# An embedding, RNN and expert kernel: tile work moved to other steps of the recurrence, its products cut into 32-row pieces

## The diff under test

- The products of router, experts, selector and expert bias, which were whole instructions over 128 tokens or 128 hidden columns, are cut by `by_rows` into pieces of 32 output rows. Router, selector and bias operands are padded with zero rows to a depth of 65 or 72 (`COMB`), where they had 64, 24 and 8.
- The transposes keep their form. `turn` is only a name for them; the one of `comb` has 72 columns instead of 24.
- The fillers stand at other half-steps on TensorE, ScalarE and VectorE. The bias product of layer 1 (`start1`) has places of its own, ahead of the input product.

On VectorE the statistics and normalisations, `h2` and the steps that build `comb` move by up to four steps in the same way; these lines are not shown here, nor is the padding of the operands.

```diff
-                    if at == (3, 1):
+                    if at == (6, 0):
                         ac.wait_ge(win_t, t + 1)
                         nc.scalar.copy(winT[0:64, 4, :], win4_ps).then_inc(win_sb, 1)
-                    if at == (4, 0):
+                    if at == (6, 1):
                         nc.scalar.copy(winT[:, 0:2, :], winT_ps[:, 0:2, :]).then_inc(win_sb, 1)
-                    if at == (4, 1):
+                    if at == (7, 0):
                         nc.scalar.copy(winT[:, 2:4, :], winT_ps[:, 2:4, :]).then_inc(win_sb, 1)
-                    if at == (8, 0):
+                    if at == (9, 1):
...
-                    if at in ((5, 0), (5, 1), (6, 1), (7, 1)):
-                        g = ((5, 0), (5, 1), (6, 1), (7, 1)).index(at)
+                    if at in ((3, 1), (4, 1), (5, 0), (5, 1)):
+                        g = ((3, 1), (4, 1), (5, 0), (5, 1)).index(at)
                         if g == 0:
                             ac.wait_ge(u_done, t + 1)
                         nc.scalar.activation(act[:, g, :], u_ps[:, g, :], ACT.Gelu).then_inc(act_done, 1)
-                    if at == (9, 0):
+                    if at == (10, 0):
                         ac.wait_ge(combT_t, t + 1)
                         nc.scalar.copy(combT[:], combT_ps).then_inc(combT_sb, 1)
...
-                    if at in ((10, 0), (10, 1), (11, 1), (12, 1)):
-
-                        g = ((10, 0), (10, 1), (11, 1), (12, 1)).index(at)
+                    if at in ((11, 0), (11, 1), (12, 0), (13, 0)):
+
+                        g = ((11, 0), (11, 1), (12, 0), (13, 0)).index(at)
...
-            def by_tokens(dst, left, right, start, stop):
-
-                for j in range(TOK // 32):
-                    last = mm(dst[32 * j:32 * j + 32], left[:, 32 * j:32 * j + 32], right,
-                              start=start, stop=stop, skip_group_check=True)
+            def by_rows(dst, left, right, start, stop):
+
+                for c in range(0, left.shape[-1], 32):
+                    last = mm(dst[c:c + 32], left[:, c:c + 32], right, start=start, stop=stop, skip_group_check=True)
                 return last
+
+            def turn(dst, left):
+
+                return nc.tensor.transpose(dst, left, id_sb[:])
...
             def input1(j):
 
-                by_columns(pre[1][j % 2], ones2[:], bias1[:], start=True, stop=False)
                 for k in range(KT):
                     by_columns(pre[1][j % 2], hid[0][:, k, BATCH + j * ROWS:BATCH + (j + 1) * ROWS], wih1_sb[:, k, :],
                                start=False, stop=False)
+
+            def start1(j):
+
+                by_columns(pre[1][j % 2], ones2[:], bias1[:], start=True, stop=False)
...
+                if w in (3, 13, 20, 29) and has["l1_new"]:
+                    if isinstance(i, int) and i == 0 and w == 3:
+                        pe.wait_ge(ld_rnn1, 64)
+                    start1((3, 13, 20, 29).index(w))
                 if w in (9, 17, 25) and has["l1_new"]:
-                    if isinstance(i, int) and i == 0 and w == 9:
-                        pe.wait_ge(ld_rnn1, 64)
                     input1(w // 8 - 1)
                 if w in (3, 11, 19) and has["l0"]:
                     input0(w // 8 + 1)
                 if has["a"]:
                     t = i + 1
-                    if w in (5, 6):
-                        if w == 5:
+                    if w in (7, 10, 11):
+                        if w == 7:
                             pe.wait_ge(gathered, 16 * (t + 1))
-                        for f in range(0, 2) if w == 5 else range(2, FT):
+                        for f in {7: (0, 1), 10: (2, 3), 11: (4,)}[w]:
                             rows = min(128, WIN - f * 128)
                             dst = winT_ps[:, f, :] if f < FT - 1 else win4_ps
-                            last = nc.tensor.transpose(dst, window[:, f * 128:f * 128 + rows], id_sb[:])
-                        if f == FT - 1:
+                            last = turn(dst, window[:, f * 128:f * 128 + rows])
+                        if w == 11:
                             last.then_inc(win_t, 1)
-                    if w in (10, 11, 12):
-                        pe.wait_ge(win_sb, 3 * t + min(w - 8, 3))
-                        for f in {10: range(0, 2), 11: range(2, 3), 12: range(3, FT)}[w]:
+                    if w in (15, 16, 18):
+                        for f in {15: (4, 0), 16: (1, 2), 18: (3,)}[w]:
+                            pe.wait_ge(win_sb, 3 * t + {4: 1, 0: 2, 1: 2, 2: 3, 3: 3}[f])
                             rows = min(128, WIN + 1 - f * 128)
-                            last = by_tokens(h_ps, winT[0:rows, f, :], conv_sb[0:rows, f, :], start=(f == 0), stop=(f == FT - 1))
-                        if f == FT - 1:
+                            last = by_rows(h_ps, winT[0:rows, f, :], conv_sb[0:rows, f, :], start=(f == 4), stop=(f == 3))
+                        if w == 18:
                             last.then_inc(conv_done, 1)
-                    if at == (12, 0):
+                    if w == 26:
                         pe.wait_ge(xn_done, t + 1)
-                        nc.tensor.transpose(xT_ps, xn[:], id_sb[:]).then_inc(xT_t, 1)
-                    if at == (14, 1):
+                        turn(xT_ps, xn[:]).then_inc(xT_t, 1)
+                    if w == 30:
                         pe.wait_ge(xT_sb, t + 1)
                         if isinstance(i, int) and i == -1:
                             pe.wait_ge(ld_rnn0, 48)
                         input0(0)
                 if has["f1"]:
                     t = i - 1
-                    if at == (3, 1):
+                    if w == 8:
                         reach(pe, index_done, i - 1)
                         fc(range(0, SUB - 1))
-                    if at == (5, 1):
+                    if w == 12:
                         pe.wait_ge(state_ready[1], 16 * (t + 1))
                         fc((SUB - 1,)).then_inc(fc_done, 1)
-                    if at == (15, 1):
+                    if w == 31:
                         pe.wait_ge(xn2_done, t + 1)
-                        nc.tensor.transpose(x2T_ps, xn2[:], id_sb[:]).then_inc(x2T_t, 1)
+                        turn(x2T_ps, xn2[:, 0:D + 1]).then_inc(x2T_t, 1)
                 if has["f2"]:
                     t = i - 2
-                    if at == (2, 0):
+                    if w == 2:
                         pe.wait_ge(x2T_sb, t + 1)
                         if isinstance(i, int) and i == 2:
                             pe.wait_ge(ld_moe, 16 * 7)
                             pe.wait_ge(moe_ready, 1)
-                        mm(logit_ps, x2T[0:D, :], router_sb[:], start=True, stop=True).then_inc(logit_done, 1)
-                    if w in (7, 8, 9):
-                        if w == 7:
+                        by_rows(logit_ps, x2T[:], router_sb[:], start=True, stop=True).then_inc(logit_done, 1)
+                    if w in (2, 4, 5, 6):
+                        g = (2, 4, 5, 6).index(w)
+                        if g == 0:
                             reach(pe, o_done, t)
-                        for g in {7: (0,), 8: (1, 2), 9: (3,)}[w]:
-                            last = mm(u_ps[:, g, :], w1_sb[:, g * 128:(g + 1) * 128], x2T[:], start=True, stop=True)
-                        if w == 9:
+                        last = by_rows(u_ps[:, g, :], w1_sb[:, g * 128:(g + 1) * 128], x2T[:], start=True, stop=True)
+                        if g == PAIRS - 1:
                             last.then_inc(u_done, 1)
-                    if at == (8, 1):
+                    if w == 19:
                         pe.wait_ge(comb_done, t + 1)
-                        nc.tensor.transpose(combT_ps, comb[:].rearrange("p c e -> p (c e)"), id_sb[:]).then_inc(combT_t, 1)
-                    if at == (9, 1):
+                        turn(combT_ps, comb[:].rearrange("p c e -> p (c e)")).then_inc(combT_t, 1)
+                    if w == 21:
                         pe.wait_ge(combT_sb, t + 1)
                         for g in range(PAIRS):
-                            last = mm(cb_ps[:, g, :], sel_sb[:, g * 128:(g + 1) * 128], hi(combT[:]), start=True, stop=True)
+                            last = by_rows(cb_ps[:, g, :], sel_sb[:, g * 128:(g + 1) * 128], hi(combT[:]), start=True, stop=True)
                         last.then_inc(cb_done, 1)
+                    if w == 22:
                         pe.wait_ge(act_done, PAIRS * (t + 1))
-                        mm(y_ps, combT[0:EXPERTS, :], b2_sb[:], start=True, stop=False, skip_group_check=True)
-                    if w in (22, 24, 26, 28):
-                        g = (w - 22) // 2
+                        by_rows(y_ps, combT[:], b2_sb[:], start=True, stop=False)
+                    if w in (23, 24, 26, 28):
+                        g = (23, 24, 26, 28).index(w)
                         pe.wait_ge(actc_done, PAIRS * t + (g + 1))
```

(61 more changed lines are left out.)

## The program it belongs to

```python
offsets = jnp.arange(-(KSIZE // 2), KSIZE // 2 + 1)          # KSIZE = 9
gathered = emb[jnp.clip(x[..., None] + offsets, 0, INP_SIZE - 1)]
h = jnp.einsum('btkh,ohk->bto', gathered, W) + b

def _rnn_layer(inp, W_ih, W_hh, b_ih, b_hh):
    pre = jnp.einsum('bsi,hi->bsh', inp, W_ih) + (b_ih + b_hh)
    def step(h, p_t):
        h = jnp.tanh(p_t + h @ W_hh.T)
        return (h, h)
    ...
a = _rnn_layer(_rnn_layer(layernorm(h), ...), ...)
h = h + a @ fc_w.T + fc_b

tokens = layernorm(h)
probs = softmax(tokens @ router_w.T)
rw, re = top_k(probs, 2); rw = rw / rw.sum(-1)
out = tokens
for e in range(8):
    y = gelu(tokens @ w1[e] + b1[e]) @ w2[e] + b2[e]
    out = out + combine[:, e:e + 1] * y                       # combine: rw at the two chosen experts, else 0
return h + out
```

## Where the time went without the edit

| | before |
|---|---|
| time, median of three runs | 372.81 us (371.34 to 373.77) |
| profiled execution, its own time | 370.64 us |
| its span | 367.6 us |
| TensorE busy with matmuls | 312.0 us, 85% |
| VectorE busy | 173.1 us, 47% |
| ScalarE busy | 143.4 us, 39% |
| TensorE clock granted in the middle of the run | 1.00 |
| chain that ended last | TensorE 71%, VectorE 11%, ScalarE 9% |

### Its profile

One profiled execution on the slowest core, in us unless ns is written; L12 is line 12 of the kernel. 1 busy time (PEld: TensorE's weight loads), 2 busy tenths in 40 slices (PEclk: granted clock), 3 DMA queues, 4 the chain that ended last, 5 costly groups with the idle time before them and its releaser, 6 DMA issues.

```text
span 367.6 us, 27436 instructions
## 1 busy us (share of the span) xinstructions
PE 312.0 (85%) x12080; PEld 235.9 (64%) x12080; DVE 173.1 (47%) x903; ACT 143.4 (39%) x706; POOL 56.2 (15%) x135
## 2 busy tenths in 40 slices
PE   5498879788898989989898989899898989898665
PEld 5365557566676767767676767667676767666544
DVE  1135344344545455464645464554546464554443
ACT  1133344333344343444444444434343444443321
POOL 1211121111211211211212112112112110110110
PEclk9579999899999999999999999999899999999965
DMA  7110101001010010101010100101010100000000
GB/s 208 37 36 4 38 4 36 5 7 37 7 35 1 4 32 4 32 4 32 3 32 0 31 5 4 32 4 32 4 32 0 36 0 7 5 10 4 7 2 8
DMA packets 7014, 7.52 MB, mean 20 GB/s; under 512 B 4769, under 2 KB 5859, under 8 KB 6972
## 3 DMA queue, kind: packets, MB, share of 16 engines
q0 software_dynamic: 1280, 4.72, 4.5%
q1 hardware_dynamic: 4666, 1.92, 2.1%
q10 hardware_dynamic: 1026, 0.25, 0.3%
HBM read 6.36 MB, written 0.52 MB: 19 GB/s over the span
## 4 chain that ended last, share of the span: by engine, by line
PE 71%; DVE 11%; ACT 9%; issue 6%; DMA 2%; POOL 0%; POOLq 0%; DVEq 0%
PE pre L459 48%; DVE z L341 9%; ACT hid L265 8%; PE bank_u L561 6%; PE bank_t L520 3%; PE bank_a L466 2%; PE bank_t L570 2%; PE bank_f L494 2%; PE bank_u L466 2%; DMA window<-in_table,row_now 2%; PE bank_f L556 1%; PE bank_f L548 1%; PE bank_f L566 1%; PE bank_a L532 1%; PE bank_u L573 1%
## 5 line engine op out<-in xcount | busy, mean ns | idle before, releaser
L459 PE MATMUL pre<-whh,hid 128*32 128x64 f32 (+3 forms) x8192 | 211.8, 224 | 33.9 <-ACT hid L265 20.8
L341 DVE STREAM_TRANSPOSE z<-pre 128x64 f32<-128x64 f32 x512 | 127.3, 249 | 170.4 <-PE pre L459 162.9
L459 PEld LDWEIGHTS pre<-whh,hid 128*32 128x32 f32 (+3 forms) x8192 | 135.1, 100 | 88.2 <-ACT hid L265 61.3
L265 ACT ACTIVATE hid<-z 128x16 f32<-128x16 f32 x512 | 110.4, 216 | 196.9 <-DVE z L341 191.5
L459 PE MATMUL pre<-wih_sb,hid 128*32 128x64 f32 x1024 | 27.4, 224 | 0.5 <-issue 0.5
L561 PE MATMUL bank_u<-x2T,w_sb 65*128 65x128 f32 x128 | 27.4, 323 | 0.0
L561 PEld LDWEIGHTS bank_u<-x2T,w_sb 65*128 65x128 f32 x128 | 18.7, 199 | 4.4 <-issue 0.2
L459 PEld LDWEIGHTS pre<-wih_sb,hid 128*32 128x32 f32 x1024 | 20.0, 113 | 0.9 <-issue 0.9
L459 PE MATMUL pre<-wih_sb,xT 66*32 66x64 f32 x512 | 19.8, 224 | 0.3 <-ACT xT L286 0.3
L220 POOL DMA_INDIRECT window<-in_table,row_now x16 | 17.6, 1097 | 14.3 <-issue 14.3
L466 PE MATMUL bank_a<-conv_sb,winT 128*32 128x64 f32 (+1 forms) x640 | 19.1, 225 | 0.6 <-ACT winT L276 0.6
(11 more groups left out here) (67 smaller groups left out, 232.7 us busy)
## 6 DMA issues: line engine op xcount, KB each, us to landing
whh<-in_whh SPq DMA_DIRECT2D x2, 256.0 KB, 3.8
out<-o_sb SPq DMA_DIRECT2D x16, 32.0 KB, 1.8
wih_sb<-in_wih SPq DMA_DIRECT2D x1, 256.0 KB, 3.6
window<-in_table,row_now POOLq DMA_INDIRECT x16, 3.6
w_sb<-in_w SPq DMA_DIRECT2D x2, 128.0 KB
conv_sb<-in_conv_w ACTq DMA_DIRECT2D x1, 128.0 KB
bias<-in_bias_rows SPq DMA_DIRECT2D x1, 128.0 KB, 3.5
id_sb<-in_ident SPq DMA_DIRECT2D x1, 64.0 KB
```

Of the source, the lines that this page charges most:

```text
L265: nc.scalar.activation(hid[l][:, :, BATCH * (slot + 1):BATCH * (slot + 2)], z[l][:, :, BATCH * q:BATCH * (q + 1)], ACT.Tanh).then_inc(stat ...
L341: nc.vector.transpose(z[l][:], pre[l][slot // SUB % 2][:, 0:D].rearrange("p (c x) -> p c x", c=KT)).then_inc(turned[l], 1)
L459: last = mm(dst[32 * j:32 * j + left.shape[-1], 0:D], left, right[:, j * D:(j + 1) * D], start=start, stop=stop, skip_group_check=True)
```

## Measured

The edit saved 6.0% of the run time.

The kernel takes 350.1 us (349.44 to 350.99) against 372.69 us in the same comparison: ratio 0.940, 95% interval 0.936 to 0.944, 22.6 us less. Ratios and their intervals leave out executions over 1.5% above the fastest of their kernel.

What follows compares the result with a forecast made beforehand. The prediction took the recurrence to bound the kernel, with TensorE doing everything else in its gaps. Savings at expert places, router and selector with bias summed to 1.7 us a tile, 27 us over 16 tiles: 346 us, range 335 to 358.

Steps and rivals of the forecast that it cites:

- The reading of the fixed cost as a change of shape: TensorE's expert products: 0.20 us fixed per group is TensorE emptying when tile shape changes on the way out, similarly in.
- The saving per tile: Each tile: 1.2 to 1.3 us from expert places, 0.4 to 0.5 from router and selector with bias; sum 1.7 us.
- the loss at the expert products: Two steps with three expert groups, one feed-forward group and a window transpose's end: 3.91 against 2.14 us, 1.77 us lost.
- 0.5 us of loss: Of the 1.77 us lost in those two steps, about 0.5 was to stay, since transposes now stand there.
- The selector's wait: Selector on TensorE: its wait for combT, 0.43 us, stays, since transpose, copy and product keep their distance.
- 16 tiles: Whole kernel: the saving of 1.7 us a tile counted over 16 tiles, 27 us.
- pieces that don't overlap: TensorE's array: 32 expert instructions instead of 8, at 0.11 us each, add 2.6 us a tile, 0.9 net; slower, chance 0.03.

## Afterwards

### Why the prediction was right, and where a step was off

The kernel became faster by 22.6 us, to 350.1 us; 27 us less and 346 us had been forecast, and the measured time lies inside the range. The main cause is the fixed cost of changing the tile's shape on TensorE: groups of products 65 or more rows deep and 32 columns wide follow one another without it here, and products 64 rows deep or 128 columns wide pay it. With the products cut into 32-row pieces of full depth and nothing moved, a pass of the loop (one tile) fell from 20.20 to 18.75 us and the kernel took 359.57 us, 14.6 less than before. With only the places changed, and the products whole, it took 369.17 us, 5.0 less.

**The reading of the fixed cost as a change of shape was right.** It had been read from the expert products, which held the next recurrent product off for 0.20 us more than 0.11 us for each of their instructions; with pieces 0.15 us of this is gone (0.42 to 0.27 us), and 0.09 on the way in. The test was the depth alone: router and selector pieces at 64 and 24 rows instead of 65 and 72, as wide and as many, cost 0.49 us a pass more (18.84 against 18.35 us), and in the timeline the router's change in and back cost 0.23 us. "TensorEngine Tiling (Array Packing)" of the Trainium skill, section Key Properties, says that changing the tiling mode drains TensorE; the trace agrees, with 0.11 us in and 0.12 us out.

**The saving per tile was undersized: 1.7 us forecast, 2.09 us measured in the loop.** The pieces gave 1.45 of it and the new places a further 0.64. Nothing is left of the loss at the expert products, which the forecast had priced together with their neighbours: two steps of after that hold three groups of expert pieces take 2.10 us between VectorE's transposes (195.40 to 197.50), and two light ones took 2.14 before. The forecast let 0.5 us of loss stay for the transposes of the window; the four steps that hold them, from 197.50 to 202.27 us, take 4.77 us, 0.57 more than four at that pace, so the 0.5 was about right, though other fillers stand there too. Where the rest of the saving lies was not separated.

**The selector's wait was right.** The forecast was that its wait for the copy of `combT` stays, and it did, at 0.43 us.

**The step that failed is "16 tiles", the saving counted once for every tile.** ScalarE's copies of x2T, one per tile, mark the passes of the loop. Ten of them, all but its first, gave the whole gain: from the copy at 102.41 to that at 306.00 us before, 203.6 us, and from 103.82 to 285.32 us after, 181.5 us, 22.1 less. (One of the ten before took 21.48 us, in a stretch with a granted clock of 0.92, so about 1.3 us of this is not the change's.) Everything else, prologue, first pass and the tiles behind the loop, took 367.6 − 203.6 = 164.0 us before and 347.7 − 181.5 = 166.2 us after, 2.2 us more. That the sum came near is in part luck: sixteen tiles at the measured 2.09 us would have been 33 us, ten at the forecast 1.7 only 17.

Those other parts are code that TensorE meets for the first time, in the loop's first pass too, and there it waits for nothing that the profile shows ("issue"): 6.1 us of such waits became 16.6, often 3.5 to 4 us apart, like the 16 KB blocks on the instruction queue, none of which come while the loop repeats. The pieces made it worse, since a tile has 1,606 matmuls and weight loads instead of 1,510: the tile behind the loop, written out as straight code that runs once, took 20.58 us before and 22.52 after, and 20.82 with whole products at the new places. Put into the loop, the same tile took 18.00 us; in a kernel that differs from after only in the order of four products, that move took 4.6 us off the whole time (353.82 to 349.19 us). That straight code loses the time is shown so; that the arrival of the blocks is what TensorE waits for is inferred.

"Runtime: NRT & Kernel Launch" of the Trainium skill, section Instruction fetch mechanics, gives blocks of 16 KiB with 256 instructions each. By that figure a tile of 1,606 is 6.3 blocks and one of 1,510 is 5.9; at some 3.5 us a block this gives an estimate of 22.0 and 20.6 us, where the straight tile took 22.52 and 20.58. The page also calls the cost of crossing a block mostly hidden and prefers full unrolling; here the trace differs, with 16.6 us of "issue" waits and a repeated loop that is 4.5 us a tile faster than straight code.

**The rival, pieces that don't overlap, 387 us, didn't happen:** eight pieces hold TensorE for 0.27 us, 0.03 us each.

### What to carry to other kernels

When small products stand between those of a chain, give them the chain's tile shape, if need be with zero rows: the change in and back costs some 0.23 us, as much as the two instructions of an expert product (0.22). Find which products pay by the distance of starts before and behind a group, not by busy time. And count in which stretches of the program a saving can arrive: straight code lost time here in step with its instruction blocks, and more and smaller instructions made it longer.

### What was not expected of the hardware

- One zero row (64 to 65 deep) makes a group of 32-column pieces 0.23 us cheaper between products of full depth; it changes neither instruction count nor output width.
- Code that TensorE runs for the first time went at about 3.5 to 4 us per 16 KB block of instructions, and the run with one more tile in the loop brought 31 blocks instead of 38. A loop body of 1,606 matmuls and weight loads repeats without any block being loaded: the first pass took 24.7 us in after, the next 18.50, the others 18.1.
- Straight code went more by its number of instructions than by its schedule. With 1,510 a tile the one behind the loop took 20.58 us at the old places and 20.82 at the new ones, where passes of the loop took 20.20 and 19.77. With 1,606 it took 22.52 to 23.67 us, where passes took 18.11 to 18.84.
